# New places for the pieces of two fused transformer layers, expert rows gathered behind three weight halves, and the causal mask as a matrix product

## The edit

The constants that place the pieces get new values; 17 pieces more stand ahead of the second attention (R0 from 38 to 55), and window 4's attention begins ahead of R0. On GpSimd's queue the upper half of wkT goes ahead of the wait for the chosen experts. The diagonal blocks of the first attention are masked by a second product into the same PSUM bank (identity times a tile of -1e30 above the diagonal) and no longer by VectorE's product behind the exponential. VectorE does a piece's evictions ahead of its row sums. The residual rows are asked for behind xT's window 2 and no longer behind window 1.

```diff
@@ -30,13 +30,18 @@
-R0 = 38
-BEGIN = (0, 4, 10, 16, R0 + 2, R0 + 31, R0 + 66, R0 + 107)
-DONE = (3, 10, 16, 26, R0 + 31, R0 + 66, R0 + 107, R0 + 154)
+R0 = 55
+B_EARLY = (0, 3, 10, 22)
+D_EARLY = (3, 10, 17, 30)
+B_LATE = (-7, 29, 62, 104)
+D_LATE = (26, 62, 102, 152)
+P_EARLY = (1, 2, 3, 7, 8, 9, 16, 17, 19)
+P_LATE = (-13, -12, -10, 15, 17, 19, 50, 52, 54, 90, 92, 95)
+BEGIN = B_EARLY + tuple(R0 + i for i in B_LATE)
+DONE = D_EARLY + tuple(R0 + i for i in D_LATE)
+PLACED = P_EARLY + tuple(R0 + i for i in P_LATE)
+PROJ = (None,) + tuple(PLACED[3 * i:3 * i + 3] for i in range(7))
 FLUSH = (3, 7)
-PROJ = (None, (1, 2, 3), (7, 8, 9), (13, 14, 15)) + tuple((DONE[w - 1] - 12, DONE[w - 1] - 10, DONE[w - 1] - 8)
-                                                          for w in (5, 6, 7))
-PROJ = PROJ[:4] + ((R0 - 4, R0 - 3, R0 - 2),) + PROJ[4:]
 NP = R0 + 8 * NG
 
 
@@ -70,21 +75,21 @@
-WO = (-38, -37, -36, -35, -34, -33, -32, -31)
-LN1 = -28
-MID = -20
-BS = (-18, -17, -16, -15, -11, -10, -9, -8)
-LN2 = (-13, -6)
+WO = (-42, -41, -39, -37, -36, -35, -34, -33)
+LN1 = -32
+MID = -21
+BS = (-20, -19, -18, -17, -13, -12, -11, -10)
+LN2 = (-14, -9)
 LN3 = NP - 19
-WO_0 = (9, 9, 10, 10, 11, 11, 12, 12)
-LN1_0 = (11, 15)
-X1_0 = 18
-GATES = 12
-MID_0 = 24
-BS_0 = (25, 25, 26, 26, 29, 29, 30, 30)
-LN2_0 = (28, 32)
-X2_0 = (35, 36)
-M_AT = tuple(range(19, 35))
+WO_0 = (14, 14, 14, 15, 16, 17, 19, 20)
+LN1_0 = (17, 22)
+X1_0 = 23
+GATES = 22
+MID_0 = 30
+BS_0 = (36, 39, 40, 41, 42, 45, 45, 45)
+LN2_0 = (41, 46)
+X2_0 = (52, 53)
+M_AT = (24, 25, 26, 27, 28, 29, 30, 31, 32, 33, 36, 39, 40, 41, 42, 44)
 
 
 def base(w):
@@ -285,7 +290,8 @@
         o_sb = take(4 * KB)
         sb = [at(o_sb + 2 * KB * i, 2 * KB) for i in range(2)]
         acc = (acc, at(o_sb, 2 * KB, F32))
-        oT = (oT[0], oT[1], at(o_sb - 4 * KB, KB), at(o_sb - 2 * KB, KB), oT[0], oT[1], oT[0], oT[1])
+        oT = (oT[0], oT[1], at(o_sb - 4 * KB, KB), at(o_sb - 3 * KB, KB), oT[0], oT[1], oT[0], oT[1])
+        negm = at(o_sb - 2 * KB, 256)
         assert pos[0] == 206 * KB, pos[0]
 
         def o_tile(f):
@@ -354,8 +360,8 @@
                       [sem(f"r_ev{i}") for i in range(3)], r_order())
         m_ring = Ring(pb[3:5], [sem(f"m_mm{i}") for i in range(2)],
                       [sem(f"m_ev{i}") for i in range(2)], m_order())
-        sc_mm, ex_sb, mk_sb, acc_sb, pv_mm, ot_sb = map(
-            sem, ("sc_mm", "ex_sb", "mk_sb", "acc_sb", "pv_mm", "ot_sb"))
+        sc_mm, ex_sb, acc_sb, pv_mm, ot_sb = map(
+            sem, ("sc_mm", "ex_sb", "acc_sb", "pv_mm", "ot_sb"))
         bn1, ln1_mv, ln1_rs, ln1_nb, x1_sb = map(sem, ("bn1", "ln1_mv", "ln1_rs", "ln1_nb", "x1_sb"))
         bn2, ln2_mv, ln2_rs, ln2_nb, x2_sb = map(sem, ("bn2", "ln2_mv", "ln2_rs", "ln2_nb", "x2_sb"))
         y3_sb, bn3, ln3_mv, ln3_rs, ln3_nb, x3_sb = map(
@@ -421,17 +427,20 @@
                 if n >= 2:
                     t.wait_ge(ex_sb, n - 1)
                 q0 = max(0, 128 * (j - 4 * k))
-                t.matmul(pb[n % 2][:, q0:512], KT[:, 128 * j:128 * (j + 1)],
-                         QT[k % 2][:, q0:512], start=True, stop=True).then_inc(sc_mm, 1)
+                diag = j >= 4 * k
+                if n == 0:
+                    t.wait_ge(cst_dve, 5)
+                mm = t.matmul(pb[n % 2][:, q0:512], KT[:, 128 * j:128 * (j + 1)],
+                              QT[k % 2][:, q0:512], start=True, stop=not diag)
+                if diag:
+                    mm = t.matmul(pb[n % 2][:, q0:q0 + 128], ident[:], negm, start=False, stop=True)
+                mm.then_inc(sc_mm, 1)
 
             def pv(k, j):
                 n = first_step(k) + j
                 if j == 0 and k:
                     t.wait_ge(ot_sb, k)
-                if j >= 4 * k:
-                    t.wait_ge(mk_sb, j + 1)
-                else:
-                    t.wait_ge(ex_sb, n + 1)
+                t.wait_ge(ex_sb, n + 1)
                 q0 = max(0, 128 * (j - 4 * k))
                 t.matmul(pb[2][:, q0:512], V0[:, 128 * j:128 * (j + 1)], pt[n % 4][:, q0:512],
                          start=(j == 0), stop=(j == 4 * k + 3)).then_inc(pv_mm, 1)
@@ -439,7 +448,7 @@
             def rowsum(k):
                 t.wait_ge(acc_sb, first_step(k + 1))
                 if k == 0:
-                    t.wait_ge(cst_dve, 4)
+                    t.wait_ge(cst_dve, 5)
                 m_ring.wait_free(t, ("rs", k))
                 for j in range(4):
                     mm = t.matmul(m_ring.bank(("rs", k))[:, j:j + 1], acc[k % 2][:, 128 * j:128 * (j + 1)],
@@ -966,18 +975,17 @@
                 v.tensor_copy(xTw[0][:, ch, :], xTf[:, ch, :]).then_inc(xc_dve, 1)
             v.wait_ge(io_cst, 3)
             v.tensor_scalar(ident[:], yb[1][:, 0:128], 0.0, None, OP.is_equal).then_inc(cst_dve, 1)
+            v.tensor_scalar(negm, yb[1][:, 0:128], 0.0, -1e30, OP.is_lt, OP.mult).then_inc(cst_dve, 1)
             v.tensor_scalar(maskA, yb[1][:, 0:512], 0.0, None, OP.is_ge).then_inc(cst_dve, 1)
-            v.wait_ge(cst_dve, 4)
+            v.wait_ge(cst_dve, 5)
             for p in range(NP):
+                for key in r_groups(p):
+                    group(key)
                 for k, j in steps_at(p):
                     n = first_step(k) + j
                     q0 = max(0, 128 * (j - 4 * k))
                     pr = pt[n % 4]
                     v.wait_ge(ex_sb, n + 1)
-                    if j >= 4 * k:
-                        v.tensor_tensor(pr[:, q0:q0 + 128], pr[:, q0:q0 + 128], maskA[:, 0:128],
-                                        OP.mult).then_inc(mk_sb, 1)
-                        v.wait_ge(mk_sb, j + 1)
                     if j == 0:
                         if k >= 2:
                             m_ring.wait_filled(v, ("rs", k - 2))
@@ -986,8 +994,6 @@
                         v.wait_ge(acc_sb, n)
                         a = acc[k % 2][:, q0:512]
                         v.tensor_tensor(a, a, pr[:, q0:512], OP.add).then_inc(acc_sb, 1)
-                for key in r_groups(p):
-                    group(key)
                 for w in range(NW):
                     if p == DONE[w] + 2:
                         m_ring.wait_filled(v, ("rs", w))
@@ -1074,12 +1080,12 @@
             lo, hi = slice(0, 512), slice(512, 1024)
             cast(wqT_s[:, :, lo], cols(wqT[:, lo]), ld_wqT[0])
             cast(wkT_s[:, :, lo], cols(wkT[:, lo]), ld_wkT[0])
+            cast(wkT_s[:, :, hi], cols(wkT[:, hi]), ld_wkT[1])
             g.wait_ge(idx_sb, 2)
             for dst, src, done in ((a_s, a_n, ld_a), (b_s, b_n, ld_b)):
                 g.indirect_dma_start(out=dst, out_offset=None, in_=src[:, :],
                                      in_offset=bass.IndirectOffsetOnAxis(ap=eidx[:, 0:1], axis=0),
                                      ).then_inc(done, 16)
-            cast(wkT_s[:, :, hi], cols(wkT[:, hi]), ld_wkT[1])
             cast(wqT_s[:, :, hi], cols(wqT[:, hi]), ld_wqT[1])
             cast(wv1_s, cols(wv1), ld_wv1)
             for w in range(4, NW):
@@ -1155,7 +1161,7 @@
             s.dma_start(out=prow_s[:], in_=prow).then_inc(ld_cst, 16)
             s.dma_start(out=iota8_s[:], in_=iota8).then_inc(ld_cst, 16)
             s.dma_start(out=gidx_s[:], in_=gidx).then_inc(ld_cst, 16)
-            s.wait_ge(ld_x[1], 16)
+            s.wait_ge(ld_x[0], 16)
             for j in range(4):
                 s.dma_start(out=x0[j], in_=x[128 * j:128 * (j + 1), :]).then_inc(ld_res0, 16)
             for k in range(NW + 1):
```

## What the kernel has to compute

```python
# layer 0: causal softmax attention, d_k = 128, then a mixture of 8 experts of rank 64
Q, K, V = x @ Wq, x @ Wk, x @ Wv
logits = where(causal, -inf, einsum('bqd,bkd->bqk', Q, K) * 128 ** -0.5)
x = layernorm(x + softmax(logits) @ V @ Wo)
gates = softmax over the top 2 of x[:, 0, :] @ Wr.T          # the first token chooses
x = layernorm(x + x + sum_e gates[e] * (x @ A[e].T) @ Bw[e].T)
# layer 1: linear attention with decay 0.99 ** (t - s) for s <= t, then a gated FFN
out = (einsum('btc,bsc->bts', x @ W_Q, x @ W_K) * decay) @ (x @ W_V)
x = layernorm(x + swapaxes(out, -2, -1).reshape(B, T, C))
h = silu(x @ wg.T / 127) * (x @ wu.T / 127)
x = layernorm(x + h @ wd.T / 127)
```

## The kernel as it stood

| | before |
|---|---|
| median of three runs | 1143.15 us |
| the profiled execution | 1142.8 us, span 1141.3 us |
| TensorE busy | 1018.0 us, 89% of the span |
| VectorE, ScalarE busy | 509.9 us, 398.3 us |
| product of 128x128 by 128x512 (L619), mean | 379 ns |
| TensorE's waits for VectorE's L905 between 225 and 545 us | 6.2 us in 7 waits, longest 1.6 us |
| spans of the eight cores | 1132.2 to 1141.3 us |

### Its profile

How to read it: one execution, slowest core, us unless ns; L and a number is a source line. 1 busy time by engine, 2 the same in 40 slices (tenths; PEclk the granted TensorE clock), 3 DMA queues, 4 the chain that set the end, 5 groups by cost and what they waited for, 6 DMA issues and landing times.

```text
span 1141.3 us, 15875 instructions; the slowest of 8 cores (1132.2 to 1141.3 us)
## 1 busy us (share of the span) xinstructions
PE 1018.0 (89%) x4952; PEld 478.0 (42%) x5050; DVE 509.9 (45%) x958; ACT 398.3 (35%) x661; POOL 47.8 (4%) x68
## 2 busy tenths in 40 slices
PE   3658878698989898989988999999999999899997
PEld 1324444344444444444434444444444444344443
DVE  1365847567584758674543123522334113422122
ACT  2345354563646455544442112221123112221111
POOL 1002000000000000000014000000000000000000
PEclk9888999899999999999999999999999999899999
DMA  8929771642434761525576997520043102410001
GB/s 158 175 38 179 127 155 40 121 121 56 111 84 121 130 157 47 122 83 107 119 181 123 179 165 150 143 74 1 7 110 111 33 1 58 108 56 1 1 28 65
DMA packets 121732, 109.59 MB, mean 96 GB/s; under 512 B 80051, under 2 KB 96436, under 8 KB 121652
## 3 DMA queue, kind: packets, MB, share of 16 engines
q1 hardware_dynamic: 100452, 71.33, 23.9%
q0 software_dynamic: 21200, 37.24, 20.4%
HBM read 97.56 MB, written 25.17 MB: 108 GB/s over the span
## 4 chain that ended last, share of the span: by engine, by line
PE 65%; DVE 11%; DMA 9%; issue 7%; ACT 6%; SPq 1%; DVEq 0%; ACTq 0%; POOL 0%; another core or an unknown queue 0%; POOLq 0%
PE pb L619 26%; PE pb L633 9%; PE pb L538 7%; DMA arena<-arena 4%; PE pb L560 4%; DMA arena<-xT 3%; DVE st L793 3%; PE pb L570 3%; PE pb L545 3%; PE pb L388 2%; PE pb L526 2%; DVE arena L887 2%; PE pb L436 1%; DMA arena<-wkT 1%; PE pb L424 1%
## 5 line engine op out<-in xcount | busy, mean ns | idle before, releaser
L619 PE MATMUL pb<-arena 128*128 128x512 bf16 x1504 | 331.3, 379 | 5.9 <-DVE arena L1026 2.4
L619 PEld LDWEIGHTS pb<-arena 128*128 128x128 bf16 x1536 | 149.8, 98 | 186.8 <-issue 7.2
L1026 DVE SCALAR_TENSOR_TENSOR arena<-pb,arena 128x512 bf16<-128x512 f32 x96 | 66.1, 691 | 247.0 <-PE pb L619 232.1
L633 PE MATMUL pb<-arena 128*128 128x512 bf16 x753 | 168.8, 383 | 8.3 <-DVE arena L954 7.5
L767 ACT ACTIVATE arena<-pb 128x512 bf16<-128x512 f32 x96 | 57.0, 597 | 252.9 <-PE pb L619 252.8
L538 PE MATMUL pb<-arena 128*128 128x512 bf16 x504 | 121.2, 383 | 12.3 <-DMA arena<-arena 8.0
L793 DVE BATCH_NORM_STATS2 st<-arena 128x6 f32<-128x512 f32 x192 | 123.5, 685 | 11.3 <-DVE arena L905 2.1
L988 DVE TENSOR_TENSOR arena<-arena 128x512 f32<-128x512 f32 (+2 forms) x136 | 87.3, 642 | 75.6 <-ACT arena L712 68.6
L633 PEld LDWEIGHTS pb<-arena 128*128 128x128 bf16 x768 | 75.6, 99 | 100.8 <-issue 12.4
L712 ACT ACTIVATE arena<-pb 128x512 bf16<-128x512 f32 (+2 forms) x144 | 78.3, 558 | 57.1 <-PE pb L424 43.9
L538 PEld LDWEIGHTS pb<-arena 128*128 128x128 bf16 x512 | 49.7, 98 | 72.2 <-issue 16.1
(11 more groups left out here) (115 smaller groups left out, 816.3 us busy)
## 6 DMA issues: line engine op xcount, KB each, us to landing
arena<-x SPq DMA_DIRECT2D x32, 512.0 KB
arena<-wgu POOLq DMA_DIRECT2D x23, 512.0 KB, 13.6
x2d<-arena SPq DMA_DIRECT2D x32, 256.0 KB, 2.8
y<-arena SPq DMA_DIRECT2D x16, 512.0 KB, 2.9
arena<-xT POOLq DMA_DIRECT2D x7, 1024.0 KB, 21.9
arena<-wdT POOLq DMA_DIRECT2D x3, 2048.0 KB, 61.2
od<-arena SPq DMA_DIRECT2D x32, 128.0 KB
arena<-od SPq DMA_DIRECT2D x16, 256.0 KB
```

Of the source, the lines that this page charges most:

```text
L619: mm = t.matmul(bank[:], wsb[:, ch, :], x3T[q % 2][:, ch, :], start=(ch == 0), stop=(ch == 7))
L633: mm = t.matmul(bank[:], hs[h][:, 128 * j:128 * (j + 1)], wd_blk[h // 8][:, h % 8, 512 * half:512 * (half + 1)], start=(h == 0), stop=(h = ...
L1026: v.scalar_tensor_tensor(hs[h], pb[2 * (f % 2) + 1][:], INV127, gs[f % 2], OP.mult, OP.mult).then_inc(hs_sb, 1)
```

## A guess before measuring

The prediction took TensorE to bound the kernel, with the change acting on its waits ahead of 532 us. It summed 2 + 7 + 10 + 4 - 3 = 20 us gained, to about 1123 us, range 1106 to 1139 us.

## Measured

New time over old: 0.9892, so faster.

The changed kernel took 1132.07 us in the median (1129.06 to 1134.12) beside 1142.57 us for the kernel before: a ratio of 0.9892, 95% interval 0.9847 to 0.9938, some 10.5 us less. Measured again beside the kernel before, the ratio was 0.9892 once more (0.9868 to 0.9916).

What follows compares the result with a forecast made beforehand.

Steps and rivals of the forecast that it cites:

- TensorE bounds the kernel: Behind 532 us TensorE is busy 578.89 of 609 us, hardly touched; the change acts in front of it.
- The upper half of wkT ahead of the router: Load no longer waits for the router's choice at 88.42 us; TensorE waits only 1.7 us for it, worth about 2 us.
- The wait of the Q product for the transposed x2: Q product waits 8.0 us; with the second norm three pieces earlier, 7 us taken as gained.
- Short waits for ScalarE and VectorE: Exponentials 6.7 us, eviction at L887 up to 3.1 us a line; 10 us of these short waits taken as gained.
- Evicting ahead of the row sums: Between 225 and 545 us, where 6.2 us were waits for L905: should save 4 us.
- The 32 products for the diagonals: Small added mask products on TensorE, at no more than 0.1 us each: 3 us against the gain.
- The way to the slower side: Router ten pieces later, wqT's last half and expert rows late, M stops one load: 1159 us; slower given 0.09.

## Looking back

### Why the prediction was right, and where its sum was not

The forecast was 20 us less, to 1123 us; measured were 10.5 us less, 1132.07 us (ratio 0.9892, 0.9847 to 0.9938). **The main cause of the outcome has two parts. On a core left at the higher clock the change brings about 27 us (1137 to 1110 us in the median), most of it idle time of TensorE in the middle stage, from the first Q product to the last stage (42.5 to 16.6 us on core 5). But in 10 of 11 executions at least one pair of cores has a lower mean clock, and these cores end about 19 us behind the others; the time is that of the slowest core.** In the trace of one such execution four cores are granted no more than 0.81 from about 90 to about 250 us. VectorE's new order does a piece's evictions ahead of its row sums. With the old order put back in the pieces ahead of R0 alone (R0 is where the second attention begins), none of five executions had such a pair and the kernel took 1118.58 us (ratio 0.9736, 0.9701 to 0.9772).

That the time came out inside the range is in part luck. For a core at the higher clock the sum was some 7 us too small (20 beside 27 us), and it has no term for the clock, which took about 14 us back from the slowest core (1118.61 us in the one execution of the changed kernel without a low pair, 1132.99 us in the median of that measurement).

- *TensorE bounds the kernel and the gain lies in its idle time ahead of the last stage.* Right in the main. Core 5 came 26.8 us earlier; the last stage brought 4.9 us of that (523.0 to 518.1 us), and TensorE's idle time in the middle stage fell by nearly 26 us (42.5 to 16.6 us).
- *The upper half of wkT ahead of the router, which chooses the experts: 2 us, since TensorE waits only 1.7 us for this load.* Too small. With the half put behind the router again, and all else as changed, TensorE waited 13.3 us for it on core 4 and 14.8 us on core 5, and the cores ended 11 us later. The 1.7 us came from the old places. In the new places the products of M, which need the half, begin 11.7 us earlier on core 4 (83.9 beside 95.6 us), while the load behind the router ends at nearly the same time (108.1 beside 106.9 us). A wait read from one schedule does not price the same load in another.
- *The wait of the Q product for the transposed x2, 8.0 us: 7 us gained.* Right: that wait no longer shows, on core 4 or on core 5.
- *Short waits for ScalarE and VectorE, as the mask leaves VectorE and M's products stand between the steps of window 3, ahead of the Q products: 10 us.* Wrong in place. Idle time up to the first Q product rose from 47.0 to 50.7 us on core 5. On core 4 the waits for the exponentials did fall in the first 225 us, from 6.7 to 2.5 us, but the transposes of the normed rows waited 8.4 us for ScalarE there, and 1.5 us before.
- *Evicting ahead of the row sums: 4 us, read from 6.2 us of waits for the expert product's eviction.* The size is about right, the waits are not the ones named. On core 5 the expert product waited 7.2 us for this eviction in the middle stage before the change; with the order and the mask alone it still waited 7.1 us, with the new places and loads alone 0.8 us. In the new places the order took some 4.5 us of idle time out of the middle stage (21.2 to 16.6 us), from other short waits for VectorE, and 8 us off a core's time in all (1117.6 to 1109.5 us).
- *What else the new places do in the middle stage: nothing in the sum.* This is the largest gain that the sum lacks. With new places and loads alone the idle time of the middle stage on core 5 fell from 42.5 to 22.3 us, of which 6.5 us were the transposes on that core; the output product's waits for VectorE fell from 8.4 to 2.5 us. That a window's output product now begins four pieces earlier, its first norm stands four and its second norm one and three pieces earlier was in the diff and was priced for the transposes alone. Which of these places brings how much, no run separates.
- *The 32 products for the diagonals: 3 us against.* Not seen as a loss: with the mask product added to the new places the cores ended 3 us earlier (1120.9 to 1117.6 us, on two chips).
- *Missing from the sum: the clock.* The prediction says nothing of the granted clock and so leaves it as it was before (0.99 behind 532 us, 0.85 between 56 and 84 us). In the changed kernel the median core at the low clock ended at 1129 us and the median of the others at 1110 us. With VectorE's old order everywhere the cores were slower by themselves (1117.6 us), none of them fell in four executions, and the kernel took 1123.41 us, less than the changed one with 1132.99 us beside it.
- *The way to the slower side, that the router comes so late that M stops for the rest of wqT.* Did not happen: TensorE waited 0.7 us for it on core 4.

Added up in this order, the places and loads brought a core 17 us, the mask about 3 us and the order about 8 us; the mask and the order on the old places brought 6 us.

What in the new order sets the low clock off is not shown. The order does not do it alone: on the old places none of four executions had a low pair, with the half of wkT behind the router again one of four, and the kernel before had one in 8 of 29. Shown is that with the new places and loads it goes with that order, on one chip (six of seven executions beside none of four). That it is the order's part ahead of R0 rests on five executions on another chip. Between 85 and 97 us TensorE is busy nearly without a gap with either order (11.9 of 12 us on core 0). But with the old order there all eight cores were still granted 0.50 to 0.62 between 82 and 85 us, and in the changed kernel's trace the four cores that then fell were granted 0.73 to 0.86. Whether that earlier rise sets it off is untested. That the low clock begins at about 90 us is read from one trace; of the executions without a trace only the mean clock of each core is known.

### What to carry to other kernels

On several cores, look at the span and the granted clock of each core before reading the slowest one: here the profile of the slowest core hid that the others had gained more than twice as much. A wait that costs little under one order of the work can cost a whole load under another, so price a moved load by where its first reader stands after the move. And a change that makes the cores faster by themselves can make the kernel slower: the early part of VectorE's new order brought a core some 4 us (1113.1 to 1109.5 us) and cost the slowest one about 14 us (1118.58 to 1132.99 us, on two chips).

### What the runs showed of the hardware

- TensorE's granted clock has a stretch at 0.81 here, on pairs of cores: in the one trace that holds it four cores fall between 88 and 90 us and stay until about 250 us. Products of 128x128 by 128x512 take 437 ns in it on core 0 and 379 ns on core 5 in the same 70 us.
- Swapping two groups of instructions on VectorE, with the same instructions on TensorE, took such pairs from 10 of 11 executions to none of 4 (from six of seven on the same chip).
